# Third stage of a convolution, attention and expert network: half of the shared feed-forward moved behind the experts

**Trace summary.** The page is one execution under the profiler, slowest core; times in us unless marked ns, Lnnn a source line. Parts: engine busy times, 40 slices in busy tenths (PEclk is TensorE's granted clock), DMA queues, the critical chain, the costliest instruction groups (busy, mean ns, idle before and its releaser), DMA issues.

```text
span 1912.8 us, 31886 instructions
## 1 busy us (share of the span) xinstructions
PE 1737.5 (91%) x9644; PEld 1437.2 (75%) x9645; DVE 1032.4 (54%) x1830; ACT 703.1 (37%) x1490; POOL 343.9 (18%) x452
## 2 busy tenths in 40 slices
PE   8998899889989999999488896999999899999982
PEld 3998777668768888888366674888778678888871
DVE  2333677754644435455466666644554635555665
ACT  1410444443333324344233335444343224334451
POOL 0300100000301212232100002300000523344330
PEclk9999999899999999999789997999999999999995
DMA  8000000000053334445500031001400025455656
GB/s 332 0 1 0 1 1 1 23 23 1 1 198 149 116 132 154 164 166 195 198 1 1 1 115 63 1 1 68 159 0 1 1 58 177 145 185 167 215 201 226
DMA packets 77430, 174.11 MB, mean 91 GB/s; under 512 B 16256, under 2 KB 22560, under 8 KB 72736
## 3 DMA queue, kind: packets, MB, share of 16 engines
q1 hardware_dynamic: 66080, 141.45, 20.8%
q0 software_dynamic: 11264, 31.53, 4.9%
HBM read 150.87 MB, written 22.08 MB: 90 GB/s over the span
## 4 chain that ended last, share of the span: by engine, by line
PE 69%; DVE 12%; issue 3%; ACT 2%; DMA 2%; POOL 0%; DVEq 0%; SPq 0%; ACTq 0%; POOLq 0%
PE PS L650 23%; PE PS L1024 18%; PE PS L1044 10%; PE PS L974 8%; PE PS L654 6%; PE PS L784 2%; DVE R L1479 2%; PE PS L821 2%; DVE SC L1567 1%; DMA WC<-in_e_gu 1%; DVE WE L1866 1%; DMA WAB<-ytok 1%; DVE GU L1469 1%; DVE mx L1556 1%; DVE stat L1438 0%
## 5 line engine op out<-in xcount | busy, mean ns | idle before, releaser
L1024 PE MATMUL PS<-WE,XE 128*128 128x512 f32 (+1 forms) x1944 | 399.1, 363 | 8.6 <-DVE WE L1866 7.3
L1024 PEld LDWEIGHTS PS<-WE,XE 128*128 128x128 f32 x1944 | 341.5, 191 | 50.3 <-issue 9.1
L650 PE MATMUL PS<-XH,GU 128*128 128x512 f32 x864 | 281.1, 394 | 11.8 <-DVE GU L1469 11.8
L1044 PE MATMUL PS<-WE,XE 128*128 128x512 f32 (+1 forms) x855 | 215.1, 403 | 13.0 <-DVE WE L1866 7.3
L1866 DVE TENSOR_TENSOR WE<-WC,WE 128x704 fp32r<-128x704 f32 (+2 forms) x144 | 191.6, 1370 | 64.7 <-ACT WE L1294 42.6
L654 PE MATMUL PS<-CST,SC 128*128 128x128 f32 (+2 forms) x1149 | 172.1, 285 | 50.6 <-DVE SC L1514 21.6
L974 PE MATMUL PS<-DN,HID 128*128 128x512 f32 x840 | 202.7, 390 | 5.3 <-DVE HID L1848 3.2
L654 PEld LDWEIGHTS PS<-CST,SC 128*128 128x128 f32 (+2 forms) x1149 | 138.6, 146 | 87.3 <-issue 32.6
L650 PEld LDWEIGHTS PS<-XH,GU 128*128 128x128 f32 x864 | 163.6, 189 | 48.4 <-DVE GU L1469 14.2
L1044 PEld LDWEIGHTS PS<-WE,XE 128*128 128x128 f32 (+1 forms) x855 | 158.6, 191 | 47.0 <-DVE WE L1866 8.0
L974 PEld LDWEIGHTS PS<-DN,HID 128*128 128x128 f32 x840 | 157.1, 188 | 39.6 <-DVE HID L1848 5.0
(11 more groups left out here) (257 smaller groups left out, 2518.4 us busy)
## 6 DMA issues: line engine op xcount, KB each, us to landing
WC<-in_e_gu SPq DMA_DIRECT2D x16, 2048.0 KB, 8.5
WC<-in_e_gu SPq DMA_DIRECT2D x32, 704.0 KB, 4.4
WC<-in_e_d SPq DMA_DIRECT2D x16, 1024.0 KB, 7.2
WC<-in_e_d SPq DMA_DIRECT2D x16, 512.0 KB, 4.2
WAB<-ytok SPq DMA_DIRECT2D x8, 1024.0 KB, 13.0
WAB<-in_fw SPq DMA_DIRECT2D x3, 2048.0 KB, 9.0
WAB<-in_base_gu SPq DMA_DIRECT2D x1, 4096.0 KB, 23.6
xrows<-SC SPq DMA_DIRECT2D x16, 256.0 KB, 2.0
```

What stands on the lines that cost most here:

```text
L650: last = nc.tensor.matmul(out, lhsT, rhs, start=n == 0, stop=n == len(pairs) - 1)
L1024: last = nc.tensor.matmul(PS[:, 2 * blk + part, 0:bw], lhsT, rhs, start=k == 0 and m == 0, stop=k == KC - 1 and m == 2)
L1044: last = nc.tensor.matmul(PS[:, 7, :], lhsT, rhs, start=m == 0 and p == 0, stop=m == 1 and p == len(pairs) - 1)
```

**Old kernel.**

| what | us |
|---|---|
| median of 3 runs | 1920.28 (1914.59 to 1922.34) |
| the profiled execution | 1914.66 |
| its span | 1912.8 |
| TensorE busy (PE) | 1737.5 (91%) |
| VectorE busy (DVE) | 1032.4 (54%) |
| ScalarE busy (ACT) | 703.1 (37%) |
| GpSimd busy (POOL) | 343.9 (18%) |
| shared feed-forward, one chunk in the chain of waits: up product, down product | 5.44 + 2.72 = 8.16 |
| stretch from 1590 to 1870 (most of the experts): TensorE busy, granted clock | 263.07 of 280, 0.98 |
| stretch from 1870 to 1913: TensorE busy, granted clock | 9.04 of 43, 0.54 |

**Computes.**

```python
def _L3_ffn_ref(hidden_states, gate_w, w1, w3, w2, s_w1, s_w3, s_w2, sg_w):
    E, K = 16, 4
    x = hidden_states.reshape(-1, H)                        # 1024 x 512
    shared = jax.nn.silu(x @ s_w1) * (x @ s_w3) @ s_w2      # 512 x 1408, 1408 x 512
    shared = jax.nn.sigmoid(x @ sg_w) * shared
    probs = jax.nn.softmax(x @ gate_w, axis=-1)
    topv, topi = jax.lax.top_k(probs, K)
    cw = jnp.zeros((T, E), probs.dtype).at[jnp.arange(T)[:, None], topi].set(topv)
    def step(acc, packed):
        w1e, w3e, w2e, cwe = packed                         # 512 x 352, 512 x 352, 352 x 512
        h = jax.nn.silu(x @ w1e) * (x @ w3e)
        return (acc + cwe[:, None] * (h @ w2e), None)
    out, _ = jax.lax.scan(step, jnp.zeros_like(x), (w1, w3, w2, cw.T))
    return (out + shared).reshape(orig_shape)
...
    t = t + _L3_ffn_ref(_ln_t(t), ...)
    x = _from_tokens(t, x)
```

**Modification.** The shared feed-forward's second half (tokens 512 to 1023) runs behind `experts(3)`; the experts follow its first half. The load back, the weighted sums (one tile in each of chunks 2 to 9) and the flips, copies and stores of the first four tiles stand within this second half; the shared part is added to the last four tiles at its end, and they are flipped then. The positions (`place`) are computed in chunks 3 and 4 of the first half in both gated feed-forwards, with the ranks in another PSUM bank, and in the third stage the slots are read at the first half's end. Buffers of the expert stage and the load back move so that the second half's inputs and weights stay; the small tables get a place of their own. In the middle feed-forward (`l == 25`) the second chunk's weights are split, and its up product stands, ahead of the last tiles' norm flips. The expert weights' first load no longer waits for the end of the feed-forward. The diff, cut to its core:

```diff
-        cols25 = [chunks(WAB[:, 6144 + 512 * n:6656 + 512 * n]) for n in range(2)]
+        cols25 = [chunks(of[:, c:c + 512]) for of, c in ((WAB, 6144), (WAB, 6656), (SC, 0), (SC, 512))]
+        def cols_of(n):
+            return cols25[n % 2 + (2 if n >= 6 else 0)]
...
-        xgT_h, xgT_l = chunks(XE[:, 0:512]), chunks(XE[:, 512:1024])
-        hT_h, hT_l = chunks(XE[:, 1024:2048], 8), chunks(XE[:, 2048:3072], 8)
+        xgT_h, xgT_l = {2: chunks(XE[:, 0:512]), 3: chunks(XE[:, 0:512])}, {2: chunks(XE[:, 512:1024]), 3: chunks(XE[:, 1024:1536])}
+        hT_h = {2: chunks(XE[:, 1024:2048], 8), 3: chunks(XE[:, 2048:2432], 3)}
+        hT_l = {2: chunks(XE[:, 2048:3072], 8), 3: chunks(XE[:, 3072:3456], 3)}
         sg_e, h_e = chunks(SC[:, 3072:4096], 2), chunks(SC[:, 4096:5120], 2)
         e_in = {2: [chunks(WC[:, 0:4096], 2), chunks(WC[:, 4096:8192], 2), chunks(WC[:, 4096:8192], 8)],
-                3: [chunks(WC[:, 4608:6016], 2), chunks(WC[:, 6016:7424], 2), chunks(WC[:, 0:1536], 3)]}
+                3: [chunks(WC[:, 4608:6016], 2), chunks(WC[:, 6016:7424], 2), chunks(H[:, 0:1536], 3)]}
         gu_w = {2: 2 * I2, 3: 2 * I3}
-        e_gu = {l: [chunks(WE[:, KC * w * m:KC * w * (m + 1)]) for m in range(2)] for l, w in gu_w.items()}
-        e_d = {l: [chunks(WE[:, 2 * KC * w + n * D * m:2 * KC * w + n * D * (m + 1)], n) for m in range(2)]
-               for l, w, n in ((2, gu_w[2], 8), (3, gu_w[3], 3))}
-
-        yk = {l: WAB[:, 0:NT * k * D].rearrange("p (t j n) -> p t j n", t=NT, j=k) for l, k in ((2, K2), (3, K3))}
-        ocol = chunks(WC[:, 0:NT * D], NT)
+        e_gu = {l: [chunks(WE[:, at + KC * w * m:at + KC * w * (m + 1)]) for m in range(2)] for l, w, at in ((2, gu_w[2], 0), (3, gu_w[3], 4096))}
+        e_d = {2: [chunks(WE[:, 16384 + 4096 * m:20480 + 4096 * m], 8) for m in range(2)],
+               3: [chunks(WE[:, 9728:11264], 3), WE[:, 0:3072].rearrange("p (c n) -> p c n", n=1024)[:, :, 0:512]]}
+        yk = {2: [WAB[:, 1024 * t:1024 * t + 1024].rearrange("p (j n) -> p j n", j=K2) for t in range(NT)]}
+        y3 = [of.rearrange("p (j n) -> p j n", j=K3) for of in (H[:, 0:2048], H[:, 2048:4096], WC[:, 4608:6656])] + [
+            of.rearrange("p (j n) -> p j n", n=1024)[:, :, 0:512] for of in (XT[:, :], WAB[:, 0:4096])] + [
+            SC[:, 1024:3072].rearrange("p (j n) -> p j n", j=K3)]
+        yk[3] = y3 + y3[:2]
+        Y_PLACES = 6
+        ocol = [WC[:, 6656 + 512 * n:7168 + 512 * n] for n in range(3)] + [SC[:, 4096:4608]] + [WC[:, 512 * n:512 * n + 512] for n in range(4)]
...
+                    if l == 3 and t >= Y_PLACES:
+                        sp.wait_ge(cmb["add"], HEAD + t - Y_PLACES + 1)
+                    sp.dma_start(yk[l][t], src[t * P:t * P + P, :, :]).then_inc(cmb[f"y{t // 2}"], 16)
...
-            sp.wait_ge(ffn["dl"], HEAD + CHUNK[3] + 2 * IS3 // P)
             experts(3)
+            last = table(sp, ordi, NT3 - 1, E3 - 1)
+            for name in ("lo0", "lo1", "dl"):
+                sp.wait_ge(exp_[3][name], HEAD + 2 * last + 2)
+                sp.sem_inc(tick, 1)
             load_back(3)
...
-            def ranks(l):
+            def ranks(l, bank):
                 s, w = rou, NT * EXP[l]["e"]
                 pe.wait_ge(s["m"], HEAD + 1 + AT[l])
-                pe.wait_ge(ffn["ye"], HEAD + NT * NORM[l] + 4)
-                product(PS[:, 7, 0:w], [(below, rt[8][:, 0:w])])
-                product(PS[:, 7, w:2 * w], [(ones, rt[8][:, 0:w])]).then_inc(s["pre"], 1)
-
-            def dense(l):
+                product(PS[:, bank, 0:w], [(below, rt[8][:, 0:w])])
+                product(PS[:, bank, w:2 * w], [(ones, rt[8][:, 0:w])]).then_inc(s["pre"], 1)
+            def result_flips(t, bank):
+                for k in range(KC):
+                    last = flip(PS[:, bank, P * k:P * k + P], R[:, t, P * k:P * k + P])
+                last.then_inc(fin_t, 1)
+            def dense(l, halves):
...
-                for half in range(2):
+                for half in halves:
                     pe.wait_ge(lnp["low"], HEAD + NT * NORM[l] + 4 * half + 4)
                     for f in range(nf):
+                        c = CHUNK[l] + nf * half + f
+                        other = 2 * ((c + 1) % 2)
                         if f in (4, 6, 8, 10) and half and l == 25:
                             norm_flips(3, f // 2 - 2)
+                        if f == 4 and not half and l != 25:
+                            pe.wait_ge(rou["gate"], HEAD + 2 + 2 * AT[l])
+                        if l == 3 and half and f in (6, 7, 8, 9):
+                            pe.wait_ge(fin_e, f - 5)
                         up(f, half)
-                        if f == 0 and not half:
+                        if f == (1 if l == 25 else 0) and not half:
                             for n in range(EARLY[l], NT):
                                 norm_flips(l, n)
@@ -991,13 +1027,21 @@
                         if f == 1 and not half and l != 25:
                             logit_flips(l)
                             pe.wait_ge(rou["z"], HEAD + 1 + AT[l])
-                        if half and f == 1 and l != 25:
-                            ranks(l)
+                        if f == 3 and not half and l != 25:
+                            pe.wait_ge(s["hm"], HEAD + c)
+                            ranks(l, other)
+                        if l == 3 and half and f in (5, 6, 7, 8):
+                            pe.wait_ge(s["hm"], HEAD + c)
+                            pe.wait_ge(cmb["add"], HEAD + f - 4)
+                            result_flips(f - 5, other)
+                        if f == 0 and half and not 0 in halves:
+                            pe.wait_ge(exp_[l]["ye"], HEAD + table(pe, tiles, 0, EXP[l]["n"], 1))
                         if f:
                             down(f - 1, half)
-                        elif half:
+                        elif 0 in halves and half:
                             down(nf - 1, 0)
-                down(nf - 1, 1)
+                down(nf - 1, halves[-1])
...
-                pe.wait_ge(ffn["ye"], HEAD + NT * (1 + NORM[l]))
+                pe.wait_ge(ffn["ye"], HEAD + NT * NORM[l] + (8 if l == 2 else 4))
...
-            dense(3)
+            dense(25, (0, 1))
+            dense(3, (0,))
             experts(3)
-
-            for t in range(NT):
-                pe.wait_ge(cmb["add"], HEAD + t + 1)
-                for k in range(KC):
-                    last = flip(PS[:, t, P * k:P * k + P], R[:, t, P * k:P * k + P])
-                last.then_inc(fin_t, 1)
+            dense(3, (1,))
+            for t in range(4, NT):
+                pe.wait_ge(ffn["ye"], HEAD + NT * NORM[3] + t + 1)
+                result_flips(t, t - 4)
...
+            def result_out(t, bank):
+                act.wait_ge(fin_t, t + 1)
+                nc.scalar.activation(ocol[t], PS[:, bank, :], ACT.Copy).then_inc(fin_e, 1)
...
+                    up_high(l, 1)
+                if not first:
+                    for n in range(EARLY[l], NT):
+                        norm_columns(l, n)
+                for n in range(first, to):
                     c = CHUNK[l] + n
-                    if n + 1 < 2 * nf:
+                    if n + 1 < to and (l, n) != (25, 0):
...
+                    if l == 3 and n == nf:
+                        act.wait_ge(exp_[3]["du"], HEAD + 2 * table(act, tiles, 0, NT3, 1))
...
+                    if l == 3 and n - nf in (5, 6, 7, 8):
+                        result_out(n - nf - 5, 2 * ((c + 1) % 2))
...
+            up_high(3, nf)
+            dense(3, nf, 2 * nf)
+            for t in range(4, NT):
+                result_out(t, t - 4)
...
+                    if n == nf and not first:
                         sums_out(0)
-                        if l != 25:
-                            place(l, 0)
                     dve.wait_ge(s["hh"], HEAD + c + 1)
                     v.tensor_tensor(hid_l[c % 2], hid[:, c % 2, :], hid_h[c % 2].bitcast(F32), ALU.subtract).then_inc(s["hl"], 1)
-                    if l != 25:
-                        if n in (0, 1, 2, 3):
+                    if l != 25 and not first:
+                        if n < 2:
                             choose(l, n)
-                        if n in (nf + 1, nf + 2):
-                            place(l, n - nf)
-                        if n == 2 * nf - 2:
+                        if n == 1:
+                            choose(l, 2)
+                        if n == 2:
+                            choose(l, 3)
+                        if n == 3:
+                            place(l, 0)
+                            place(l, 1)
+                        if n == 4:
+                            place(l, 2)
+                        if n == (nf - 1 if l == 3 else 2 * nf - 2):
                             slot_tokens(l)
+                    if l == 3 and 2 <= n - nf < 2 + NT:
+                        m = n - nf - 2
+                        combine(3, m, m // 2, m)
                 if l == 25:
```

(139 more changed lines are left out.)

**Predicted.** The prediction took TensorE's idle 42.7 us behind the last expert product as the time to cover. Its terms, -35.5 + 2 + 7 + 5 - 3 = -24.5 us, taken from the median, gave 1896 us, 8 in 10 between 1886 and 1908.

**After the run.** Faster: a run takes 1.7% less time than it did.

The changed kernel takes 1886.43 us (median of 4, 1883.66 to 1887.67) against 1917.75 us of the kernel before (median of 4): a ratio of 0.9833, 95% interval 0.9806 to 0.9859, or 31.3 us less. Its profiled execution took 1883.66 us, with a span of 1881.7 us against 1912.8.

What follows compares the result with a forecast made beforehand.

Steps and rivals of the forecast that it cites:

- the covered tail: Kernel's end: of 42.7 us behind the last expert product about 7 us stay exposed, so 35.5 us go.
- result flips between the products: Second half of the shared feed-forward: the first four results' flips stand between products and cost 2 us.
- a gap ahead of the experts: First half's end: routing must now finish within that half, so TensorE waits for the first rows; 7 us added.
- a lone down product and a lower clock: One more lone down product at a half's end and a lower clock after both gaps: 5 us added.
- an earlier chunk in the middle feed-forward: Middle feed-forward: its second chunk comes earlier and gives back some 3 us.
- the positions are ready near 1432, so the slots arrive near 1483: Routing, by count of chunks: first rows near 1490, while the first half has ended near 1480.

**Why the prediction was right in direction and too small.**

The forecast was 1896 us with 1886 to 1908, a gain of 24.3 us from a kernel of 1920.3 us. The changed kernel took 1886.4 us, at the lower edge of the range, and gained 31.3 us on the 1917.8 us that the kernel before took beside it. The difference of 9.6 us is thus 7.0 us of gain that was not forecast and 2.5 us of the starting point. The sum had five terms: -35.5 us for the covered tail, 2 for result flips between the products, 7 for a gap ahead of the experts, 5 for a lone down product and a lower clock, and -3 for an earlier chunk in the middle feed-forward. The main cause of the gain is the covered tail, which shrank from 42.7 to 7.5 us.

**The main cause held.** The kernel before left TensorE without work for 42.7 us behind its last product: 5.7 us for the last rows' store, 8.2 for the first rows back, 24.3 of weighted sums, 4.5 for the last result. The change puts half of a dense feed-forward there, which had to be run anyway, and a tail of 7.5 us stays. That is -35.1 us, against -35.5 forecast. It was tested from the other side: with the same order, but load back, sums and results put behind the half again, the kernel took 1914.8 us, 28.4 more; with only the sums and results behind it, 1908.5 us, 22.1 more. So 22 us are the covered sums and first results and 6 us the covered load back. The 3.4 us that stay with both put back aren't earned by the order either: the tail is then 38.3 us and not 42.7, as the last expert tile's store is still covered, while the way from the third stage's first product to its last is no shorter (492.6 us against 490.6 before the change). The Trainium skill, "DMA: Bandwidth & Descriptors", "Rules for kernel authors", advises to issue a transfer early, compute, and wait for it late; the trace agrees for the load back, whose 12.8 us ahead of and beside the sums no longer hold up anything: VectorE's first sum starts at 1803.78 without a wait.

**The step that failed: "the positions are ready near 1432, so the slots arrive near 1483".** The positions of the routing, which VectorE computes, must be ready before GpSimd can scatter the slots, and the first expert's rows hang on these. From this came 7 us for a gap ahead of the experts. In the trace the scatter starts at 1426.7 in a kernel whose third stage starts 3.1 us later, thus 8.4 us earlier than the count of chunks had it: 44.1 us behind the stage's start and not 52.5. It was one chunk (8.16 us) off. In the kernel before, VectorE splits the fourth chunk's hidden values at 1412.0 and the fifth's at 1420.2. The positions stand behind the fourth and take VectorE 9.9 us; a start near 1432 fits the fifth. The slots thus came in time, and TensorE waited 2.82 us, as before: the term was 0. It was 0 by a small margin. In the traces of the two kernels with the sums put back, which do the same up to there, TensorE waited 4.07 and 4.49 us for the first gathered rows, up to 1.7 us more. The mechanism was sound. With the positions one chunk later the scatter started 52.5 us behind the stage's start, just as forecast, TensorE waited 12.65 us, and the kernel took 1894.5 us, 8.1 more.

**5 us for a lone down product and a lower clock: a cost that did not come.** No row stood behind this size. The 2 us for flips were about right, with 2.39 us measured in the second half. But the two halves grew by 1.0 us in all, as TensorE idled 8.0 us in them against 9.1 before, and the experts didn't grow. The clock was counted as a new cost, but it was an old one: the first expert product took 6.31 us ahead of the change and 6.11 behind it (3.8 to 4.1 later on), as it stands behind the same short gap in both. At the other new boundary there is no gap. The second half's first weights are split while the last expert's product runs, and the up product follows it at once, at the full clock (10.9 us for two chunks, 5.4 each).

**-3 us for the middle feed-forward: wrong in sign.** The idle time there was read as time that an early product could fill. It did fill, but the wait that set it was ScalarE's and VectorE's, and it was then longer by itself, with a slower product behind it. The stretch took 204.8 us against 202.1, and with that part alone undone 202.1 again: +2.7 us instead of -3. Of this, 1.9 us are longer idle time (9.7 us in the stretch against 7.8) and 0.8 us slower products. Of the clock the Trainium skill says in "TensorE: Matmul & The Clock Gate", "Part 1: The HAM clock gate", that an idle array falls to 1.2 GHz and a busy one is let up to 2.4 GHz; the trace agrees, with 0.50 granted behind 8.0 us of idle time and 0.99 behind the next product.

Term by term the errors are +0.4 us (tail), -7 (gap), -6.1 (down product, clock and flips, measured in the halves and the experts) and +5.7 (middle feed-forward), -7.0 us together. That the total missed by no more than this is in part luck, as costs of 13 us that did not come stand against a part that cost instead of saving. With the 0.5 us by which the changed kernel's trace lay behind already ahead of the middle feed-forward, they lead from the -24.5 us of the sum to the -31.1 of the spans (-24.5 - 7.0 + 0.5 = -31.0).

**What to carry to other kernels.**

A tail in which TensorE is idle is best covered with work that has to be done anyway and that the tail does not depend on; what matters is then that the helper engines have room beside it, here 3.1 us of sums in the 4.9 us that VectorE had free in a chunk. When work moves to an earlier place in a pipeline, read its new time from the engine that will do it, not from a count of the stages of another engine: one chunk was the difference between a wait of 2.82 us and one of 12.65. Filling an idle stretch from its front gains nothing when what ends it comes no sooner, and the product behind it may pay for it with the clock.

**What the runs showed of the hardware.**

The gather of the first expert tile's rows took longer the sooner it was issued behind the first load of the expert's weights. In the trace of the changed kernel it was issued 8.7 us behind the load (1483.72 against 1475.04) and landed after 3.3 us; with the middle feed-forward's old order it was 8.4 us behind, and again took 3.3 us. With load back and sums put back it was 5.5 us behind and took 5.0 us, with the sums alone put back 5.1 us behind and 5.4 us, and with the positions a chunk later 4.8 us behind and 6.0 us (1491.08 to 1497.10). That the load beside it caused the difference is likely, but no run changed the load alone.
